# Flamingo-style decoder, second layer: weighted values taken over three key tiles at a time instead of two

### What does this kernel compute?

```python
scale = DIM_HEAD ** (-0.5)                       # 64 ** -0.5
xn = layer_norm(x, ln_g, ln_b)                   # 8 x 56 x 128
cn = layer_norm(context, cln_g, cln_b)           # 8 x 1500 x 128
q = (xn @ Wq).reshape(b, n, HEADS, DIM_HEAD).transpose(0, 2, 1, 3) * scale
kv = cn @ Wkv
k, v = (kv[..., :DIM_HEAD], kv[..., DIM_HEAD:])
sim = jnp.einsum('bhid,bjd->bhij', q, k)
attn = jax.nn.softmax(sim, axis=-1)
out = jnp.einsum('bhij,bjd->bhid', attn, v)
out = out.transpose(0, 2, 1, 3).reshape(b, n, INNER) @ Wo
```

### What does the change do?

The products of the second layer are done three tiles at a time at steps 1, 7, 13 and 19 in place of two tiles at a time at steps 1, 5, 9, 13, 17 and 21. The three tiles of step 1 are the last ones of the batch before. After the last batch three tiles are left in place of two. The matmuls themselves, their number and their operands stay; the first layer's order is unchanged.

```diff
+TOGETHER = 3
...
-                    elif p % 4 == 1:
-                        for t_ in ((p - 5) // 2, (p - 5) // 2 + 1):
+                    elif p % (2 * TOGETHER) == 1:
+                        first = (p - 1) // 2 - TOGETHER
+                        for t_ in range(first, first + TOGETHER):
                             if t_ >= 0:
                                 values(A, L, s, par, t_)
                             elif s > 0:
                                 values(A, L, s - 1, 1 - par, NT + t_)
...
                 if not exists(s, 1):
-                    for t_ in (range((NH2 - 2 - LAG) // 2 + 1, NT) if L.n == 0 else range(NT - 2, NT)):
+                    for t_ in (range((NH2 - 2 - LAG) // 2 + 1, NT) if L.n == 0 else range(NT - TOGETHER, NT)):
                         values(A, L, s, par, t_)
```

### What did one profiled run look like?

The page is one execution under the profiler, slowest core; times in us unless marked ns, Lnnn a source line. Parts: engine busy times, 40 slices in busy tenths (PEclk is TensorE's granted clock), DMA queues, the critical chain, the costliest instruction groups (busy, mean ns, idle before and its releaser), DMA issues.

```text
span 682.4 us, 12307 instructions
## 1 busy us (share of the span) xinstructions
PE 590.8 (87%) x4422; PEld 358.3 (53%) x4422; DVE 451.9 (66%) x911; ACT 360.0 (53%) x756; POOL 180.2 (26%) x215
## 2 busy tenths in 40 slices
PE   3778998998999966999798999999999999989553
PEld 2435565565567745777653545454545454536322
DVE  4876866866864645665466877777777777674365
ACT  2335665665767745464246575757575555543032
POOL 1300000000000422324201354545444444636100
PEclk9789999999999976999888999999999999999966
DMA  4520422542855022017000001010100000000000
GB/s 128 136 72 11 111 72 57 168 118 64 217 130 114 2 105 78 10 57 143 13 0 1 25 33 28 30 30 29 38 20 12 1 11 1 1 1 1 1 0 13
DMA packets 29132, 35.54 MB, mean 52 GB/s; under 512 B 16948, under 2 KB 20668, under 8 KB 29080
## 3 DMA queue, kind: packets, MB, share of 16 engines
q1 hardware_dynamic: 29080, 34.86, 19.3%
HBM read 23.41 MB, written 0.23 MB: 35 GB/s over the span
## 4 chain that ended last, share of the span: by engine, by line
PE 74%; DVE 16%; issue 4%; ACT 3%; POOL 1%; DVEq 0%; ACTq 0%; POOLq 0%
PE bank L1351 11%; PE bank L1284 10%; PE bank L1339 6%; PE bank L1316 6%; PE bank L1273 6%; PE bank L1321 5%; PE bank L1266 5%; PE bank L1323 4%; PE bank L1487 4%; DVE mxc L685 4%; PE bank L1507 4%; PE bank L1545 2%; PE bank L1258 1%; PE bank L1583 1%; DVE rsum L714 1%
## 5 line engine op out<-in xcount | busy, mean ns | idle before, releaser
L685 DVE TENSOR_REDUCE mxc<-bank 128x1 f32<-128x500 f32 x336 | 216.3, 673 | 111.3 <-PE bank L1284 109.4
L1104 ACT ACTIVATE P<-bank 125x448 f32<-125x448 f32 x288 | 144.7, 546 | 39.6 <-PE bank L1323 21.3
L381 POOL TENSOR_TENSOR partial<-w,partial 125x448 f32<-125x448 f32 x56 | 66.3, 1189 | 53.6 <-ACT w L1104 31.8
L591 POOL TENSOR_TENSOR MB<-mx,mmask 128x224 bf16<-128x224 f32 x16 | 9.2, 578 | 247.2 <-DVE mx L691 213.5
L1321 PE MATMUL bank<-QS,KS 128*125 128x448 bf16 x192 | 71.6, 373 | 1.6 <-ACT QB L1075 0.9
L1316 PE MATMUL bank<-QS,KS 128*125 128x224 bf16 (+1 forms) x384 | 69.3, 274 | 2.1 <-DVE O L675 1.0
L1323 PE MATMUL bank<-QB,KS 128*125 128x448 bf16 x192 | 68.3, 356 | 0.0
L1284 PE MATMUL bank<-KS,QS 128*128 128x500 bf16 x168 | 61.4, 379 | 3.8 <-DVE mxc L685 3.7
L1339 PE MATMUL bank<-P,values 125*32 125x168 f32 (+1 forms) x1536 | 58.4, 267 | 2.6 <-ACT P L1104 2.6
L1104 ACT ACTIVATE w<-bank 125x448 f32<-125x448 f32 x96 | 50.9, 549 | 16.7 <-PE bank L1323 16.3
L1339 PEld LDWEIGHTS bank<-P,values 125*32 125x32 f32 x1536 | 41.3, 109 | 23.6 <-issue 8.5
(11 more groups left out here) (210 smaller groups left out, 937.9 us busy)
## 6 DMA issues: line engine op xcount, KB each, us to landing
xT<-in_ctxT SPq DMA_DIRECT2D x8, 750.0 KB, 4.4
ctxN<-in_ctx SPq DMA_DIRECT2D x8, 750.0 KB
KS<-halves SPq DMA_DIRECT2D x48, 93.8 KB, 2.2
KS<-partial SPq DMA_DIRECT2D x32, 93.8 KB, 2.2
QS<-in_ctx SPq DMA_DIRECT2D x4, 750.0 KB
w<-in_L_ffn_w SPq DMA_DIRECT2D x2, 1024.0 KB
KS<-O SPq DMA_DIRECT2D x16, 93.8 KB, 2.2
KS<-KS SPq DMA_DIRECT2D x8, 187.5 KB, 2.6
```

The source lines that it names most:

```text
L381: unit.tensor_tensor(SP[:, half, :], a, other, ALU.add).then_inc(A[f"sum{half}"], 1)
L685: nc.vector.tensor_reduce(mxc[:, rt * NCH + j:rt * NCH + j + 1], bank[(c + par) % 2][:, 0:CH], AX.X, ALU.max)\
L1104: nc.scalar.activation(probabilities(L, k), score_bank[k % RING_S][0:KT, 0:HALF], ACT.Exp, scale=scale)\
```

### How fast was the old version?

| | |
|---|---|
| time, median of 3 runs | 684.34 us (684.3 to 684.45) |
| profiled execution: its own time | 684.5 us |
| profiled execution: its span | 682.4 us |
| TensorE matmul busy | 590.8 us (87%), 4422 |
| VectorE busy | 451.9 us (66%), 911 |
| ScalarE busy | 360.0 us (53%), 756 |
| GpSimd busy | 180.2 us (26%), 215 |
| chain that ended last, by engine | PE 74%, DVE 16%, issue 4%, ACT 3% |
| TensorE busy from 439.66 to 472.69 us (one batch) | 32.51 of 33.03 us, granted clock 1.00 |

### Did it help?

New time over old: 1.0121, so slower.

The changed kernel takes 692.88 us (median of 6 runs, 691.13 to 694.34), the kernel before in the same 6 rounds 684.39 us. The ratio is 1.0121, with a 95% interval of 1.0104 to 1.0139: slower by 8.5 us, in the direction of the forecast but outside its range.

The account below looks back on a forecast made before the run. TensorE was taken to bound the second layer (busy 32.51 of 33.03 us a batch). Six batches losing 0.90 + 0.35 - 0.69 = 0.56 us, first even, last gaining 0.7, gave 2.6 us slower: 687.0 us, between 683.0 and 690.0.

Parts of the forecast that it names:

- three turns saved: Second layer: two of six groups go and step 19's joins the row maxima's narrow matmuls, saving 0.69 us a batch.
- the late wait: Steps 20 to 1, without a group between: TensorE's M chunks wait for VectorE's maxima and additions, estimated at 0.35 us a batch.
- The early wait: Step 7's M chunk, without step 5's group ahead, waits 0.90 us for step 5's maximum, behind the reciprocal on VectorE.
- The first batch about even: First batch of the second layer: no reciprocal but more chunks, so about no gain or loss.
- The last batch gains 0.7 us: Last batch of the second layer: it has no chunks and gains about 0.7 us.
- The rival of the forecast: Later batch slack absorbs VectorE's waits, so turns alone count: near 680.5 us; chance of faster by over 0.2%: 0.18.

### Why the direction was right and the size too small

Terms: a group is the products of two or three key tiles with the values, on matmuls of 64 columns; a turn is the change between these and matmuls on the full array; a chunk is the score matmul (M) from which VectorE takes row maxima; the sums at step 2 of a batch are those of the batch before, and VectorE takes their reciprocal. Waits are taken from start to start, less the usual distance.

The main cause of the 8.5 us: the group of two tiles at step 5 had been TensorE's work while VectorE took the reciprocal of the sums (2.96 us), the multiplication behind it and the row maximum of step 5. Without it TensorE comes to steps 6 and 7 too early and waits for VectorE: 1.06 us in each of five batches, 1.55 us in the sixth. With only the reciprocal replaced by a copy of 0.62 us in those six batches the regrouped kernel went from 692.88 to 686.1 us, 1.4 us above the kernel before in the same rounds, while the same copy moved the kernel in twos by only 1.0 us (684.7 to 683.68). With only the early half of a batch regrouped the whole loss was there (693.87 us), with only the late half 2.5 us (687.02 against 684.57 for the kernel before in the same rounds). That these two add up to more than the whole comes, in the traces, from the last batch, where both ran a few us at a lower granted clock; over the six batches the halves add up to the whole, 5.58 and 1.14 against 6.75 us.

The forecast summed 0.90 us of waiting early in a batch and 0.35 us late in it, less 0.69 us for three turns saved: 0.56 us in each of six batches, about nothing in the first and 0.7 us gained in the last. Three steps failed: the late wait was sized at half, the first batch was put at nothing, and the last batch was put at a gain. Term by term:

- The early wait was placed and signed rightly, and its size was near: 1.06 us in five batches in place of 0.90. The forecast saw the chunk of step 7 waiting for the maximum of step 5; 0.68 us of the wait comes a step sooner, at the transposes that write the bank which the reciprocal still reads. The end of the wait is set by the maximum in both readings. But the forecast took off only the 1.65 us of the group and left its turn in TensorE's way to step 7 (0.30 us going in where 0.21 is usual, 0.24 us coming out where 0.19 is usual), 0.14 us in all, while it counted the same turn as saved. A turn saved ahead of a wait only makes the wait longer.
- The late wait was the term sized worst: 0.73 us, not 0.35. The 0.35 was an estimate from maxima of 0.67 us and additions of 0.61 us on VectorE. In the trace the addition among those maxima took 0.84 us, beginning while GpSimd was adding too: 0.23 of the 0.38 us that were missing. The rest was not traced to one cause; VectorE began the six chunks after standing idle 2.94 us, with nothing done ahead.
- The turns were sized rightly. With VectorE's load cut, the regrouped kernel's batch was 0.42 us shorter than that of the kernel in twos, with 0.34 us of waiting still in it: 0.76 us for three turns. The Trainium skill, "TensorEngine Tiling (Array Packing)", Key Properties, says that changing the tiling mode, not just the tile, drains TensorE. The trace agrees that the change costs time: a group of two takes 1.65 us ahead of full-width matmuls and 1.56 us ahead of narrow ones.
- So a batch lost 1.06 + 0.73 - 0.69 = 1.10 us; the trace has 1.11 to 1.13 in five batches. The sixth lost 1.16 us by another sum: it has no transposes early and no chunks late, so the early wait was 1.55 us, 0.50 us came at step 12, 0.28 us of an old wait went, and the late wait was not there. Twice the forecast's 0.56, times six batches, makes 3.4 us of the error.
- "The first batch about even" failed: it lost 1.71 us, 1.40 of it in the early half alone. It has no reciprocal, but two chunks at some steps, and a VectorE addition of 1.49 us beside GpSimd's; the chunk of step 7 waited 0.96 us there (1.15 from the score matmul, less 0.19). In the old order the group of step 5 stood over that addition too. Two more new waits, of 0.34 and 0.37 us, and the 0.73 us at step 0, less the turns, make up the 1.71 us.
- "The last batch gains 0.7 us" failed: it lost 0.45 us. Its first gate product (a matmul of the feed-forward part that is done there) needs VectorE's weight means, and the group ahead of it had filled most of that wait: TensorE's idle time there grew from 0.4 to 2.1 us. At the second gate product it fell from 1.5 to 0.3 us, and 0.3 us came ahead of the output products. What followed the last sums was 0.42 us shorter.

The rival of the forecast, waits that are taken up by slack later in the batch, did not happen. TensorE's waits for keys in the second layer's attention are the same 2.6 us in both traces, and those for exponentials the same 0.6 us, so neither gave anything back; the late half by itself adds 0.29 us in each of five batches.

### What carries over to other kernels?

A block of work on the busiest engine can be the cover for a slow chain on another one; before blocks are merged, ask of each block that moves which result is being made beneath it and who needs it next, and do so in the first and the last batch too. Count the saved turns only against those waits: here three turns at 0.25 us each stood against 1.8 us of waiting a batch. Merging helps where the other engine has slack in the denser steps between the groups: here the five batches with chunks to their end became shorter only with VectorE's maxima and reciprocal both cut, by 0.42 us each. The same groups cost 8.5 us with the reciprocal on VectorE and 2.4 us over the kernel in twos without it.

### What did the runs show of the hardware?

- The same addition of 125x448 elements on VectorE took 0.61 us alone, and 0.84 us (at 471.84) and 1.49 us (in the first batch) when it began while GpSimd was adding tiles (471.06 to 472.19 and 374.69 to 375.82 us); in both places it ended 0.48 to 0.49 us after GpSimd's. Where VectorE began first, it kept its time and GpSimd's addition was the longer one: in the kernel before, 0.62 us on VectorE from 446.59 and 1.52 us on GpSimd from 446.68, where GpSimd's usual time is 1.13. So what counted was which of the two began first. That they hold each other up was read from the traces and not tried by itself.
- TensorE's granted clock fell from 1.00 to 0.50, the lower of its two levels, behind a wait of 2.05 us in the last batch of one profiled execution, and matmuls of 448 columns took 0.58 us in place of 0.35. The changed kernel waited as long at the same place with the clock at 1.00, so the wait alone does not decide it.
